# Feed-forward normalisations on ScalarE, one PSUM chain for the last block, preparation by single tiles

**Trace summary.** How to read it: one execution, slowest core, us unless ns; L and a number is a source line. 1 busy time by engine, 2 the same in 40 slices (tenths; PEclk the granted TensorE clock), 3 DMA queues, 4 the chain that set the end, 5 groups by cost and what they waited for, 6 DMA issues and landing times.

```text
span 1663.9 us, 30455 instructions
## 1 busy us (share of the span) xinstructions
PE 1554.2 (93%) x10720; PEld 1287.8 (77%) x10720; DVE 1150.5 (69%) x2548; ACT 1079.8 (65%) x2159; POOL 954.1 (57%) x911
## 2 busy tenths in 40 slices
PE   6878999999999999999999999999978989999986
PEld 5766787878787888887888888888756778888764
DVE  6867777787787788787787878878776443332456
ACT  5777887877787788787887878878744332221212
POOL 2657767767677776677787777777612221111132
PEclk9989999999999999999999999999998999999998
DMA  8769999999999999999999999998977001110031
GB/s 271 257 146 210 184 208 179 200 197 188 202 182 207 176 210 198 190 192 206 183 185 188 176 192 189 181 189 183 173 218 253 26 26 38 39 40 1 0 126 51
DMA packets 661096, 268.84 MB, mean 162 GB/s; under 512 B 608433, under 2 KB 619185, under 8 KB 658769
## 3 DMA queue, kind: packets, MB, share of 16 engines
q1 hardware_dynamic: 660944, 266.90, 75.2%
HBM read 69.70 MB, written 29.36 MB: 60 GB/s over the span
## 4 chain that ended last, share of the span: by engine, by line
PE 66%; DVE 10%; POOL 8%; ACT 6%; DMA 6%; issue 3%; SPq 2%; POOLq 0%; ACTq 0%; DVEq 0%
PE s_ps L980 16%; PE x_ps L118 15%; PE f_ps L118 13%; PE o_ps L994 11%; PE fd_ps L118 6%; POOL qf L1563 2%; POOL q_low L1570 2%; DMA qs<-q_raw 2%; DMA pt<-pk 2%; POOL qs L1560 2%; DMA weff_in<-weff 2%; PE x_ps L1003 2%; ACT ot_high L1201 1%; DVE f_stats L1435 1%; SPq L778 1%
## 5 line engine op out<-in xcount | busy, mean ns | idle before, releaser
L1393 DVE SCALAR_TENSOR_TENSOR pk<-s_ps,pk 128x512 f16<-128x512 f32 (+7 forms) x512 | 386.0, 754 | 116.2 <-ACT pk L1183 114.3
L1175 ACT ACTIVATE s_ps<-s_ps,nbias 128x512 f32<-128x512 f32 (+7 forms) x512 | 366.2, 715 | 90.6 <-DVE nbias L1380 81.8
L1380 DVE CUSTOM_DVE_ANT_0 s_ps<-s_ps,far_sb 128x512 f32<-128x512 f32 (+7 forms) x512 | 387.8, 757 | 44.4 <-PE s_ps L980 44.2
L1183 ACT ACTIVATE pk<-s_ps 128x512 f16<-128x512 f32 (+7 forms) x512 | 336.1, 656 | 14.9 <-DMA pt<-pk 9.3
L994 PE MATMUL o_ps<-lat,pt 128*128 128x130 f16 x4608 | 309.3, 220 | 8.5 <-ACT o_norm L1192 8.5
L994 PEld LDWEIGHTS o_ps<-lat,pt 128*128 128x128 f16 x4608 | 265.2, 97 | 41.5 <-issue 33.9
L980 PE MATMUL s_ps<-k_high,q_high 128*128 128x512 f32 (+3 forms) x768 | 279.2, 364 | 13.8 <-POOL q_low L1570 9.7
L1560 POOL TENSOR_TENSOR qs<-qs,sin_q 64x512 f32<-64x512 f32 x128 | 164.5, 1285 | 200.6 <-DMA qs<-q_raw 193.7
L980 PE MATMUL s_ps<-k_low,q_high 128*128 128x512 f32 (+3 forms) x768 | 258.2, 348 | 0.0
L1608 POOL TENSOR_TENSOR mid_low<-mid,mid_high 128x512 fp32r<-128x512 f32 (+1 forms) x44 | 57.8, 1313 | 304.0 <-ACT mid_high L1272 304.0
L980 PE MATMUL s_ps<-k_high,q_low 128*128 128x512 f32 (+3 forms) x768 | 225.7, 348 | 0.0
(11 more groups left out here) (134 smaller groups left out, 2611.6 us busy)
## 6 DMA issues: line engine op xcount, KB each, us to landing
weff_in<-weff SPq DMA_DIRECT2D x64, 256.0 KB, 3.2
qs<-q_raw SPq DMA_DIRECT2D x256, 64.0 KB, 2.2
weff<-weff_sb SPq DMA_DIRECT2D x8, 1024.0 KB, 5.7
wo_sb<-wo SPq DMA_DIRECT2D x16, 512.0 KB, 4.9
m_fold<-m_in SPq DMA_DIRECT2D x8, 1024.0 KB, 6.8
m_in<-m_fold SPq DMA_DIRECT2D x8, 1024.0 KB, 6.2
xin<-x SPq DMA_DIRECT2D x16, 256.0 KB, 5.1
wqn_sb<-wqn SPq DMA_DIRECT2D x8, 512.0 KB, 6.9
```

Of the source, the lines that this page charges most:

```text
L1175: e.activation(M.scores_of(i), M.scores_of(i), ACT.Exp, bias=M.nbias[:, i % 4:i % 4 + 1], scale=-1.0).then_inc(S.exp)
L1183: e.activation(M.halves_of(i)[:, :, 0, :], M.tiles_of(i), ACT.Copy, scale=P_SCALE).then_inc(S.p_high)
L1380: e.tensor_tensor_reduce(out=s, in0=s, in1=M.far_sb[:, SEQ - width:SEQ], scale=1.0, scalar=3e38, op0=ALU.add, op1=ALU.min, accum_out=M.nbi ...
L1393: e.scalar_tensor_tensor(out=M.halves_of(i)[:, :, 1, :], in0=M.tiles_of(i), scalar=P_SCALE, in1=M.halves_of(i)[:, :, 0, :], op0=ALU.mult, ...
```

**Starting point.**

| | us |
|---|---|
| median of 3 runs | 1669.9 (1668.94 to 1671.69) |
| the profiled execution | 1665.7 |
| its span, first to last instruction | 1663.9 |
| granted TensorE clock, mean | 0.984 |
| PE busy | 1554.2 (93%) |
| DVE, ACT, POOL busy | 1150.5, 1079.8, 954.1 (69%, 65%, 57%) |

**Reference program.**

```python
x = x + layernorm(attention(layernorm(x)))      # x2 = x + layernorm(attn)
x = x + layernorm(ffn(layernorm(x)))

def layernorm(x, eps=1e-5):
    m, v = mean(x), var(x)
    return (x - m) / sqrt(v + eps)

def ffn(x):                                     # 512 -> 1376 -> 512
    gate, up = x @ (w_gate * s_g).T, x @ (w_up * s_u).T
    return (silu(gate) * up) @ (w_down * s_d).T
```

**Change tried.** Five things are done.

1. The normalisations of the feed forward (`residual`, `normal`, `finish`) move from DVE to ACT: one ACTIVATE with function Identity, scale = 1/deviation and bias = a new value `f_shift` = -mean/deviation. DVE makes the shift in `inverse`, with one more instruction behind the reciprocal.
2. In the last block (`tb` 3) groups 4 and 5 are summed in one PSUM chain per tile, in four banks: the two `fd_ps` and the two `ft_ps`. The turn `down_part` does the matmuls of group 4, `down 5` goes on with `start=False`, and only then DVE adds the bank to `f_acc`: four adds fewer.
3. The side work is cut into portions of one tile instead of two, and is given out at other paces (PACES, DOWN_PACES, LAST_PACES); all four `finish` of a block come in front of the next group 4 `down`.
4. Block 0's weights are split at three places within its preparation (SPLIT_AT) and not behind it; the preparation starts earlier (EARLY_START 6.3 for 8.34, EARLY_EVERY 1.66 for 2.51), and the attention's last outputs stand later (END_STEP 16.49 for 10.86, END_EVERY 3.75 for 3.22).
5. At the end POOL adds x2 for tiles 12 and 13 as well; DVE does it for 14 and 15 alone.

```diff
-END_STEP, END_EVERY = 10.86, 3.22
+END_STEP, END_EVERY = 16.49, 3.75
-EARLY_START, EARLY_EVERY = 8.34, 2.51
+EARLY_START, EARLY_EVERY = 6.3, 1.66
-PACES = (5, 3, 4)
+PACES = (7, 2, 6)
+DOWN_PACES = (0, 7, 3, 6)
+SPLIT_AT = (6, 12, 16)
+LAST_PACES = (4, 2, 6, 2, 5)
...
-def chain(e, out, pairs):
+def chain(e, out, pairs, start=True, stop=True):
     for n, (stationary, moving) in enumerate(pairs):
-        ins = e.matmul(out, stationary, moving, start=n == 0, stop=n == len(pairs) - 1)
+        ins = e.matmul(out, stationary, moving, start=start and n == 0,
+                       stop=stop and n == len(pairs) - 1)
...
+BY_POOL = range(NT - 2)
...
+        self.last_banks = self.d_ps + self.ft_ps
+    def down_bank(self, g, i):
+        return self.last_banks[i % TT] if g == LAST and i >= NT - TT else self.d_ps[DOWN[g, i] % 2]
...
 # prepare_order, finish_order
-    for two in (tiles[:2], tiles[2:]):
+    ones = [range(i, i + 1) for i in tiles]
+    for two in ones:
         yield "moments", 0, two
         yield PAUSE
...
 # feed_forward_order, the last block's downs
                 if g0 == LAST and tb0 == NTB - 1:
+                    if i == NT - 2:
+                        yield "down_part", NT - 1
+                    yield "down", g0, i
                     yield "moments", 2, range(i, i + 1)
                     yield "deviations", 2, range(i, i + 1)
                     if i > tb0 * TT:
-                        yield "inverse", 2, range(i - 1, i)
-                        yield "finish", range(i - 1, i)
-                else:
-                    yield from waiting.advance()
+                        yield from last_order(i - 1)
+                    continue
+                if g0 < LAST - 1 or tb0 < NTB - 1:
+                    yield "down", g0, i
+                elif i < NT - 1:
+                    yield "down_part", i
+                yield from waiting.advance((LAST_PACES if g0 >= LAST - 1 else DOWN_PACES)[i % TT])
...
 # tensor_program, down
+        if tb == NTB - 1 and g >= LAST - 1:
+            bank = M.last_banks[t]
+            if g < LAST:
+                w.wait_ge(*free["d"][t] if t < 2 else (S.ft_low, NT))
...
+        last = tb == NTB - 1 and g == LAST
+        ins = chain(e, bank[:, :], pairs, start=not last, stop=last or g < LAST - 1 or tb < NTB - 1)
...
 # scalar_program
+    def apply_norm(which, i, dst):
+        one = which == 2 and i >= NT - TT
+        w.wait_ge(S.f_rstd[which], norm_count(range(i, i + 1) if one else block(i // TT)))
+        return e.activation(dst, M.acc_of(i), ACT.Identity, bias=M.shift[:, which, i:i + 1],
+                            scale=M.f_rstd[:, which, i:i + 1])
...
 # vector_program, inverse
+        e.scalar_tensor_tensor(out=M.shift[:, which, t], in0=M.f_mv[:, which, t, 0], scalar=-1.0,
+                               in1=M.f_rstd[:, which, t], op0=ALU.mult, op1=ALU.mult
+                               ).then_inc(S.f_rstd[which])
-    def apply_norm(which, i, dst):
-        return e.tensor_scalar(dst, M.acc_of(i), M.f_mv[:, which, i, 0:1],
-                               M.f_rstd[:, which, i:i + 1], ALU.subtract, ALU.mult)
```

More of the change, by code:

```diff
@@ L247, in w_views, with y_count @@
     return t[:, 0:FG * DM].rearrange("p (k m) -> p k m", k=FG)
+BY_POOL = range(NT - 2)
+def y_count(i):
+    return sum((n in BY_POOL) == (i in BY_POOL) for n in range(i + 1))
 def block(tb):
@@ L585, in complete, with last_order @@
             yield from self.advance()
+def last_order(i):
+    yield "inverse", 2, range(i, i + 1)
+    yield "finish", range(i, i + 1)
 def feed_forward_order():
@@ L593, in feed_forward_order @@
     yield PAUSE
[L594 to L597, removed]
+    n = 0
+    for turn in prepare_order(0):
+        yield turn
+        if turn == PAUSE:
+            n += 1
+            for part in range(3):
+                if SPLIT_AT[part] == n:
+                    yield "split_weights", 0, part
+                    yield PAUSE
+    yield PAUSE
     yield ("attention_over",)
@@ L646, in feed_forward_order @@
                 yield from waiting.advance()
-    yield "inverse", 2, range(NT - 1, NT)
-    yield "finish", range(NT - 1, NT)
+    yield from last_order(NT - 1)
     yield ("over",)
@@ L687, in sum_of, with norm_count @@
     return S.sum_more, SUM_MORE[g, j] + 1
+def norm_count(tiles):
+    return 2 * (tiles[0] // TT + 1 if tiles[0] < NT - TT or len(tiles) > 1
+                else NTB - 1 + tiles[0] - (NT - TT) + 1)
 def part_of(S, g, i):
+    if g == LAST - 1 and i >= NT - TT:
+        g -= 1
     if g == 0:
@@ L847, in finish_load @@
             if i >= 2 * TT:
[L848 removed]
+                w.wait_ge(S.y_pool, y_count(i - 2 * TT))
             else:
@@ L1091, in down, with down_part @@
                            wh[0:rows, k, :], wl[0:rows, k, :])
-        chain(e, M.d_ps[b][:, :], pairs).then_inc(S.down)
-        free["d"][b] = part_of(S, g, i)
+        last = tb == NTB - 1 and g == LAST
+        ins = chain(e, bank[:, :], pairs, start=not last, stop=last or g < LAST - 1 or tb < NTB - 1)
+        if last or g < LAST - 1 or tb < NTB - 1:
+            ins.then_inc(S.down)
+    def down_part(i):
+        down(LAST - 1, i)
     run(dict(transpose_x=transpose_x, project=project, transpose_latents=transpose_latents,
@@ L1289, in scalar_program @@
              split_weights=split_weights, attention_over=attention_over, turn_tile=turn_tile,
-             gate_up=gate_up, down=down))
+             gate_up=gate_up, down=down, residual=residual, normal=normal, finish=finish))
 def vector_program(e, M, S):
@@ L1499, in finish @@
         for i in tiles:
-            apply_norm(2, i, M.acc_of(i)).then_inc(S.n2)
-        for i in tiles:
-            if i >= NT - TT:
+            if i not in BY_POOL:
                 w.wait_ge(S.n2, i + 1)
@@ L1610, in gate_up, with residual @@
         last[:] = S.mid_low, n + 1
+    def residual(i):
+        w.wait_ge(S.n0, i + 1)
+        w.wait_ge(S.fx_in[i % (2 * TT)], DMA * (i // (2 * TT) + 1))
+        w.wait_ge(*last)
+        e.tensor_tensor(M.acc_of(i), M.acc_of(i), M.xin_of(i), ALU.add).then_inc(S.x2)
+        last[:] = S.x2, i + 1
     def finish(tiles):
         for i in tiles:
-            if i < NT - TT:
+            if i in BY_POOL:
                 w.wait_ge(S.n2, i + 1)
```

58 lines of the change are left out of this document (28 added, 30 removed).

**Effect.** Change in run time: -1.0%.

Median 1653.5 us (four runs, 1651.7 to 1655.0) against 1670.8 on the same chip (1668.9 to 1672.6): ratio 0.990, 95% interval 0.988 to 0.991, 17.3 us less. Predicted were 1654 and 15.9 less. The profiled execution has a span of 1653.2 us, only 10.7 under that of before. Both numbers have to be accounted for.

The account below looks back on a forecast made before the run. PE's waits bound the kernel outside its fully busy stretch, the largest for DVE's adds behind two normalisations. 12.5 + 2.9 + 1.5 - 3.5 + 2.5 = 15.9 us; 1669.9 - 15.9 = 1654 us, range 1647.5 to 1660.5.

Parts of the forecast that it names:

- The last set: Groups 4 and 5, 1559.7 to the end: PE's three waits for DVE's adds and their clock loss go, 12.5 us gained.
- 0.2 us to spare: Groups 4 and 5: first add ends at 1582.2, PE's second down at about 1582.4, so the wait goes.
- rivals C: Banks' wait only shrinks: first add 1 us later than reckoned, some 4 us back, 1658 us; chance 0.06.
- F: The four normalisations still hold up the adds, on ACT through `mid`; nearly no change, 1668 us; chance 0.01.
- The tail: End of the kernel to the last add: 2.9 us gained, with the four dropped adds (688 ns each) as core.
- rival D: The shift waits for POOL; two in the tail, at most 1.3 us each, so 2 us: 1656 us; chance 0.08.
- The ScalarE normalisation: One normalisation on ACT takes some 800 ns, 0.1 us overlapping the next; bounds 632 ns and 1.4 us.
- Rival B: Preparation later than walked: an ACT normalisation takes 1.0 us or more, some six per block on the path; 1659; chance 0.13.
- The start: Start of the feed forward, 1219 to 1249.5: first gate matmul at about 1248.0, 1.5 us gained; bounds 0 and 3.6.
- Block 1: Block 1's preparation: PE idle about 8 us before the transposes, first at S + 30.3; costs 3.5 us, bounds 0 and 6.
- Blocks 2 and 3: 1293.8 to 1372.6: three small waits per block, 4.9 us in all for 7.4 before; gain 2.5 us, bounds 0 and 5.
- Rival A: Preparation gains too: no clock fall in block 1, idle nearer 4 us; blocks 2 and 3 give 5; 1648; chance 0.18.

Follow-up runs that it names:

- last_set_alone: Kernel before with only groups 4 and 5's normalisations of blocks 0 to 2 on ScalarE with the shift, one-tile portions, new paces: 1658.4 us, ratio 0.993.
- start_as_before: Changed kernel with attention outputs, block 0's preparation and group 0's weight split put back as before, normalisations still on ScalarE: 1655.5 us against 1653.0.
- preparation_on_dve: Changed kernel with the preparation's normalisations (residual, normal) back on VectorE, in the new order: 1655.1 us, ratio 0.989 to the kernel before.
- order_alone: Kernel before with groups 4 and 5's normalisations kept on VectorE, one-tile portions, placed behind the adds of group 4: 1658.6 us, ratio 0.992.

**Why the prediction held, term by term.**

**The last set: 12.5 predicted, 12.9 measured** (8.1 in e, 4.8 in f; 12.1 in the time of last_set_alone). The chain of the changed kernel at the first block reads

```profile
1569.34 0.71 PE fd_ps L121 x3
1570.05 0.02 issue
1570.07 0.70 DVE f_acc L1559
...
1570.82 1.67 PE fd_ps L121 x6
1572.49 11.13 PE f_ps L121 x48
1583.62 5.57 PE fd_ps L121 x24
```

24 matmuls in 5.57 us, where the earlier trace rows had a wait and 4.29 us for twelve. The step "0.2 us to spare" held: no wait, so rivals C and F are out.

**The tail: 2.9 predicted, 1.7 measured** (18.0 in last_set_alone, 16.3 here). The last add comes 16.3 us behind the last gate_up, not 15. PE's part was right (4.9 us to the first sum). Two steps failed. The four dropped adds were named its core; they give 1.3. And the four inverses, sized at 0.35 us each, take 0.39, 0.66, 0.69 and 0.30 us with the shift, 0.6 more in all. The chain of the last tiles:

```profile
1644.48 0.06 DVE f_rstd L1518
1644.54 0.02 issue
1644.56 0.58 DVE f_shift L1520
1645.14 0.61 DVE f_acc L1559
...
1646.77 0.59 DVE f_shift L1520
...
1647.38 0.82 ACT f_acc L1341
...
1649.03 0.17 DVE f_shift L1520
```

The shift of one value per partition takes 0.3, 0.58, 0.59 and 0.17 us. That is rival D in kind, at 0.15 and 0.4 us a piece and not 1.3; I gave it a chance of 0.08, and it belonged in the sum.

**The ScalarE normalisation: 0.8 predicted, 0.805 measured**, and 0.72 in a row, so the 0.1 of overlap is there too. Rival B's first condition, 1.0 us or more, did not come.

**The start: 1.5 predicted, some 2.5 measured** (times of start_as_before). The mechanism was right for a, where the profiles have about 1 us (median 119.6 in the four with the old start, 118.8 in the eight with the changed kernel's code there, each with a spread of 3 us or more, so between 0 and 2 perhaps). The step left out is the clock behind the first gate matmul, 1.2 us or more, although showed it: 7.08 us for 24 matmuls that take 5.5 elsewhere. The prediction carried those 7.1 us over into the new kernel. "First gate matmul near 1248" failed as written, and the sign of being wrong, "after 1249.5", came true (1254.92): both leaned on an absolute time, and 5.4 us of it were lost before any changed turn.

**Block 1: a cost of 3.5 predicted, 3.2 measured** in c. Predicted were the first transpose at S + 30.3 and 8 us of idle time; measured 28.9 and 8.5. The chain in front of it:

```profile
1254.92 5.77 PE f_ps L121 x24
...
1263.24 3.99 DVE w_low L1537 x4
...
1272.96 2.23 ACT f_acc L1341 x3
...
1275.20 1.28 ACT L1322
...
1276.50 0.61 ACT gate L1322
...
1278.56 1.27 POOL mid_low L1663
...
1280.00 1.27 POOL f_acc L1671
...
1282.98 0.82 ACT f_tmp L1341
```

This is the walk of the prediction with its pieces, and nearly all of the 1.4 us by which the transpose is early lie in the first of them: 5.77 us for the first 24 matmuls, where the walk kept the 7.1 of the old start's slow clock. The end of the group's split comes at S + 12.3 for 13.6, and from there to the transpose the walk has 16.7 us and the trace 16.6. Counted from S, as the prediction counts, block 1's first slice ends at 46.4 and not 47.8, a cost of 2.0; the other 1.2 are what the start's clock gives back in b. That 3.5 and 3.2 agree depends in part on where the stretch is cut. (The pieces of the prediction add up to S + 48.2, 0.4 more than it wrote.) The gate starts 0.02 us behind the load, as in the earlier trace rows, so the drain that the Trainium skill ("ScalarE: Activation LUTs", What ACT_TABLE_LOAD costs) puts behind each load does not show here either.

**Blocks 2 and 3: 2.5 predicted, 3.8 measured**, inside its bounds. Per block the wait at the first transpose is 0.8 us for 1.05, the one at the next transposes 0.5 for 1.0, and the one at the third down 0.3 for 0.35. That in this order the engine makes no difference I had not said; preparation_on_dve shows it.

**Not in the sum:** the plain part is 0.3 us longer.

Measured sum, from the stretches: 12.9 + 1.7 + 1 + 1.2 - 3.2 + 3.8 - 0.3 = 17.1 us, beside 17.3 in the times. The prediction's 15.9 was short by 1.3 in blocks 2 and 3, by 0.7 in the start, 0.4 in the last set and 0.3 in block 1, and too high by 1.2 in the tail. That 1654 came so near to 1653.5 is in part luck: these errors have both signs, and the forecast started from a median of 1669.9 where the kernel before measured 1670.8. Rival A's first condition (no clock loss, 4 us of idle time in block 1) is refuted by the 8.5 us; its second half, more from blocks 2 and 3, came true in part. Its support was misread, too: in the earlier trace rows ACT is busy for 20 of the 44 us and free for 24.

**What to carry to other kernels.**

Ask of a wait whether the engine or the place in its queue is at fault before moving work to another engine: here putting the same instructions behind the adds gave three quarters of the gain in the last set. Work moved to another engine queues in front of what that engine did before; ScalarE's copies out of PSUM became the wait in two of the experiments. Price a stall with the slow clock behind it, and compare profiles by stretches between common events, since one execution's absolute times carried 5 to 10 us of variation from ahead of the changed part.

**What the runs showed of the hardware.**

A DVE instruction can wait for POOL's running instruction to end. In the tail of the changed kernel, POOL and then DVE in the timeline:

```profile
1643.86 1.26 POOL L1679 TENSOR_TENSOR f_acc<-f_acc,f_xin 128x512 f32<-128x512 f32 x1 [0.94 <-ACT f_acc L1341]
1646.07 1.26 POOL L1679 TENSOR_TENSOR f_acc<-f_acc,f_xin 128x512 f32<-128x512 f32 x1 [0.94 <-ACT f_acc L1341]
...
1644.56 0.58 DVE L1520 SCALAR_TENSOR_TENSOR f_shift<-f_mv,f_rstd 128x1 f32<-128x1 f32 x1
1646.77 0.58 DVE L1520 SCALAR_TENSOR_TENSOR f_shift<-f_mv,f_rstd 128x1 f32<-128x1 f32 x1
```

POOL's adds end at 1645.12 and 1647.33, the shifts at 1645.14 and 1647.35; alone a shift takes 0.16. The in-place normalisation ends 0.28 us behind POOL's instruction in order_alone and takes 0.55 alone (in the tail); in before two of them spanned two adds and a `mid_low` of POOL, which is where the 4.12 us of the earlier trace rows came from. ScalarE's normalisations took no longer beside POOL: four in a row 2.92 us in the changed kernel at 1585.58, while POOL did a `mid_low` and its adds. The Trainium skill ("SBUF — State Buffer", Who interferes with whom) says that a DVE instruction with two SBUF inputs contends with a GpSimd instruction that reads SBUF, and that `tensor_scalar` can do so too in its two-port mode; the one that comes second is blocked, not slowed. The traces agree for the shift, which reads two SBUF operands: 0.58 for 0.16 us, up to POOL's end. Whether the `tensor_scalar` ran in such a mode here no run shows. That DVE waits only for what is left of POOL's instruction is why rival D's 1.3 us was an upper end.
